# A second layer norm spread over three engines: mean and 1/sigma on ScalarE, the product with 1 + cb on GpSimd, the sum and the largest value on VectorE one tile later

## The chip, the cores and the metric

The kernel runs on the eight cores of one Trainium2 chip, the same program on each, with one sequence of the batch of eight per core; the cores exchange nothing. A time is the device time of the slowest core in microseconds (us). Each core has five engines with queues of their own, served in order: TensorE (PE) for matrix products, VectorE (DVE), ScalarE (ACT), GpSimd (POOL) and SyncE (SP), which here issues DMAs. An instruction that waits for a semaphore holds up all that stands behind it in its queue.

## The reference, cut to what matters

One block: a modulated layer norm, attention with 16 heads, a gated residual, a second modulated layer norm, and a ternary feed-forward product on activations that are quantised row by row. The last stage, which the change touches, computes:

```python
x = x + ga * attention(...)                    # the output projection ends here
h = layernorm(x) * (1 + cb) + sb               # layernorm: (x - m) / sqrt(v + 1e-5)
# in the feed-forward part, with w ternary (OUT_F x IN_F):
act_scale = 127.0 / max(max(abs(h), axis=-1, keepdims=True), 1e-05)
h_dq = clip(round(h * act_scale), -128, 127) / act_scale
x = x + gb * (einsum('bsi,oi->bso', h_dq, w * weight_scale) + bias)
```

A sequence has 2048 rows of 1024 float32 values; cb, sb, ga and gb are vectors of 1024 that a row of `c` gives.

## The kernel before, in words

The program is written engine by engine: the order of each engine's queue is the order of the code in its block, and counting semaphores (`s_...` between engines, `d_...` for DMAs) tie the queues together. There is no scheduler. The stages are: modulation vectors and first layer norm, keys, queries and values, attention (64 rounds, in which TensorE and ScalarE's exponentials alternate), and the last stage.

In the last stage rows are taken in 16 tiles of 128 rows (`NT = 16`). For a tile k:

- TensorE multiplies the attention output with the output weights (L960, 16 matmuls into two PSUM banks; from the third tile on it waits for x1 of tile k-2, L956), and four turns later runs the feed-forward product of tile k-4 (L976, 16 matmuls), which needs the transposed quantised rows `qT` and the epilogue of the tile two before (L973).
- VectorE's turn k (L716 to L759): x1 = product + x, with the row sums as a by-product (L722); the feed-forward epilogue of tile k-5, which adds the second residual (L729); m, m squared and the variance from the sums (L734 to L738, 128x1 each); the quantising scale of tile k-1 from its largest value (L743 to L746); then for tile k the three whole-row passes hr = (x1 - m) * (1 + cb) (L752), hr = hr * r + sb (L755) and the largest absolute value (L758).
- ScalarE's turn k (L450 to L472): the squares of x1 with their row sums (L455), r = exp(-0.5 * ln(v + eps)) (L458, L460); then for tile k-1 z = hr * scale + a constant whose addition rounds (L468), and q = z less the constant, in bfloat16 (L471).
- GpSimd adds gbias to x1 (L366), once hr no longer needs x1.
- SyncE's turn k issues the load of x for tile k+4 (L267), the store of finished tile k-5 (L272) and the DMA transpose of q of tile k-1 (L279).

hr has three buffers, x1 seven, q and z two, `qT` and x four.

Of the kernel before, what the change touches and what calls it, by code (L numbers as in the profile page):

```python
# [8 lines left out]
AF = mybir.ActivationFunctionType  # L9
ALU = mybir.AluOpType  # L10
AX = mybir.AxisListType

D = 1024
S = 2048
NT = S // 128
# [9 lines left out]
def build_nc():  # L25
# [35 lines left out]
    hr = sb("hr", [128, 3, D], F32, 112)  # L61
# [55 lines left out]
    sh = small("sh", [128, NT], F32)  # L117
# [61 lines left out]
    s_ma, s_mp, s_me = sem("ma"), sem("mp"), sem("me")  # L179
    s_tn, s_wo, s_row = sem("tn"), sem("wo"), sem("row")  # L180

    s_wop, s_x1, s_q2, s_v3, s_r3 = sem("wop"), sem("x1"), sem("q2"), sem("v3"), sem("r3")
    s_u, s_as, s_z, s_q, s_xg = sem("u"), sem("as"), sem("z"), sem("q"), sem("xg")
    s_ffp, s_out, s_h2, s_am = sem("ffp"), sem("out"), sem("h2"), sem("am")
# [25 lines left out]
    with nc.Block() as blk:  # L210
# [73 lines left out]
        @blk.gpsimd  # L284
        def _(g):
            g.dma_start(gcol[:, :], g_h.rearrange("o (k p) -> p (o k)", p=128),
                         allow_slow_non_contiguous=True).then_inc(d_gb, 16)
            g.dma_start(bcol[:, :], be_h.rearrange("o (k p) -> p (o k)", p=128),
                         allow_slow_non_contiguous=True).then_inc(d_gb, 16)
            g.dma_start(wsb[:, :], ws_h.partition_broadcast(128)).then_inc(d_ws, 16)  # L290

            def load_qk(p):
                for w, wh in enumerate((wq_h, wk_h)):
                    g.dma_start(wqk[:, p % 2, w, :, :],
                                wh[:, p * 128:(p + 1) * 128].rearrange("(k r) c -> r k c", r=128)
                                ).then_inc(d_qk[p % 2], 16)


            g.memset(vt0[:, :, :, 64:128], 1.0)
            g.wait_ge(s_acc, 10)  # L300
            load_qk(0)
            for i in range(8, NT):
                if i == 12:
                    g.wait_ge(s_acc, 16)
                g.dma_start(xt[i][:, :], x_h[i * 128:(i + 1) * 128, :]).then_inc(d_x[i], 16)
            g.dma_start(wv[:, :, :], wv_h[:, 0:512].rearrange("(k r) c -> r k c", r=128)
                        ).then_inc(d_v[0], 16)
            g.dma_start(wv2[:, :, :], wv_h[:, 512:1024].rearrange("(k r) c -> r k c", r=128)
                        ).then_inc(d_v[1], 16)
            g.wait_ge(s_y, 6)  # L310
            g.memset(vt1[:, :, :, 64:128], 1.0).then_inc(s_one, 1)
            g.wait_ge(s_y, 12)
            load_qk(1)

            def mod_load(part, kc, n):
                if n >= 2:
                    g.wait_ge(s_ma, n - 1)
                g.dma_start(wst2[:, n % 2, :],  # L318
                            wm_h[kc * 128:(kc + 1) * 128, part * D:(part + 1) * D]
                            ).then_inc(d_m[n % 2], 16)  # L320

            def guard_root(e):

                c = 4 * (e // 4 % 2) + e % 4
                g.wait_ge(s_g, e + 1)
                if e > 0:
                    g.wait_ge(s_nb, e)
                g.tensor_tensor(gsq[:, :], gpr[:, :], halfc[:, :], ALU.pow).then_inc(s_gs, 1)  # L328
                g.wait_ge(s_gs, e + 1)
                g.tensor_scalar(negB[:, c:c + 1], gsq[:, :], -0.125, None, ALU.mult  # L330
                                ).then_inc(s_nb, 1)

            g.wait_ge(s_const, 1)
            guard_root(0)
            guard_root(1)
            for h in range(59):
                if h > 0 and unit(h - 1) is not None:
                    w, up, ub = unit(h - 1)
                    if w == 0:
                        guard_root(4 * up + ub)  # L340
                if h == 32:

                    g.wait_ge(s_vl, 20)
                    g.dma_start(gbias[:, :], fb_h.partition_broadcast(128)).then_inc(d_fb, 16)
                if h == 34:
                    g.wait_ge(s_pv, 256)
                    for b in range(2):
                        g.dma_start(pk[:, b, :], pk_h[b * 128:(b + 1) * 128, :]).then_inc(d_pk, 16)
                if h + 2 in PARTW:
                    n, kc, _ = PARTW[h + 2]  # L350
                    mod_load(PART[n][0], kc, 8 * n + kc)
                if h % 8 == 3 and h < 48:

                    g.wait_ge(s_fp, h - 1)
                    load_qk(h // 8 + 2)

            g.wait_ge(s_fe, 58)
            for kc in range(8):
                if kc >= 4:
                    g.wait_ge(s_wo, kc - 3)  # L360
                g.dma_start(wos[:, kc % 4, :], wo_h[kc * 128:(kc + 1) * 128, :]
                            ).then_inc(d_wo[kc % 4], 16)

            for k in range(NT):
                g.wait_ge(s_h2, k + 1)
                g.tensor_tensor(x1[:, k % 7, :], x1[:, k % 7, :], gbias[:, :], ALU.add  # L366
                                ).then_inc(s_xg, 1)

        @blk.scalar
        def _(a):  # L370
# [79 lines left out]
            for k in range(NT + 1):  # L450
                if k < NT:
                    a.wait_ge(s_x1, k + 1)
                    if k >= 2:
                        a.wait_ge(s_q2, k - 1)
                    a.activation(jkb[:, k % 2, :], x1[:, k % 7, :], AF.Square,  # L455
                                 accum_out=ssq[:, k:k + 1]).then_inc(s_q2, 1)
                    a.wait_ge(s_v3, k + 1)
                    a.activation(lv2[:, k:k + 1], va2[:, k:k + 1], AF.Ln, bias=epsc[:, 0:1])  # L458
                    a.drain()
                    a.activation(r2[:, k:k + 1], lv2[:, k:k + 1], AF.Exp, scale=-0.5  # L460
                                 ).then_inc(s_r3, 1)
                if k >= 1:
                    i = k - 1
                    a.wait_ge(s_as, i + 1)
                    if i >= 2:
                        a.wait_ge(s_q, i - 1)
                        a.wait_ge(d_qt[(i - 2) % 4], 16 * ((i - 2) // 4 + 1))
                    a.activation(zr[:, i % 2, :], hr[:, i % 3, :], AF.Identity,  # L468
                                 bias=magc[:, 0:1], scale=asc[:, i:i + 1]).then_inc(s_z, 1)
                    a.wait_ge(s_z, i + 1)  # L470
                    a.activation(q8[:, i % 2, :], zr[:, i % 2, :], AF.Identity,  # L471
                                 bias=nmagc[:, 0:1]).then_inc(s_q, 1)  # L472

        @blk.vector
        def _(v):
# [240 lines left out]
            for k in range(NT + 5):  # L716
# [14 lines left out]
                if k < NT:  # L731
                    c = slice(k, k + 1)
                    v.wait_ge(s_q2, k + 1)
                    v.tensor_scalar(m2[:, c], sh[:, c], 1.0 / D, None, ALU.mult)  # L734
                    v.scalar_tensor_tensor(mm2[:, c], sh[:, c], 1.0 / D, sh[:, c],
                                           ALU.mult, ALU.mult)
                    v.drain()
                    v.tensor_scalar(va2[:, c], ssq[:, c], mm2[:, c], 1.0 / D,  # L738
                                    ALU.subtract, ALU.mult).then_inc(s_v3, 1)
                if 1 <= k <= NT:  # L740
                    c = slice(k - 1, k)
                    v.wait_ge(s_am, k)
                    v.tensor_scalar(arc[:, c], amx[:, c], 1e-5, 1.0 / 127.0, ALU.max, ALU.mult)  # L743
                    v.drain()
                    v.reciprocal(asc[:, c], arc[:, c]).then_inc(s_as, 1)
                    v.tensor_scalar(rsc[:, c], arc[:, c], wsb[:, 0:1], None, ALU.mult)  # L746
                if k < NT:
                    c = slice(k, k + 1)
                    v.wait_ge(s_r3, k + 1)
                    if k >= 3:  # L750
                        v.wait_ge(s_z, k - 2)
                    v.scalar_tensor_tensor(hr[:, k % 3, :], x1[:, k % 7, :], m2[:, c], cb1[:, :],  # L752
                                           ALU.subtract, ALU.mult).then_inc(s_u, 1)
                    v.wait_ge(s_u, k + 1)
                    v.scalar_tensor_tensor(hr[:, k % 3, :], hr[:, k % 3, :], r2[:, c], sbr[:, :],  # L755
                                           ALU.mult, ALU.add).then_inc(s_h2, 1)
                    v.wait_ge(s_h2, k + 1)
                    v.reduce_max(amx[:, c], hr[:, k % 3, :], AX.X, apply_absolute_value=True  # L758
                                 ).then_inc(s_am, 1)  # L759

        @blk.tensor
        def _(t):
# [251 lines left out]
```

## Time and profile before

| | |
|---|---|
| runs | 860.47 us median of 3 (859.38 to 867.7) |
| profiled execution | 857.77 us; its slowest core (core 5) has a span of 856.0 us |
| spans of the cores | 851.3 to 856.0 us, granted TensorE clock 0.962 to 0.968 |
| busy, share of the span | TensorE 86%, ScalarE 77%, VectorE 63%, GpSimd 14% |
| last stage | from the first L722 at 712.5 us to the last L729 at 851.5 us |
| its steps | 16 tiles, L722 from 712.5 to 831.5 us |

The share of busy time is a mean over the stages. Of the last stage the line view and the timeline tell more: a line of the line view has a group of instructions with its durations and its first and last start; a line of the timeline has one instruction, or several alike in a row, and in brackets how long its engine was idle before it and which instruction ended that. An idle engine costs something only where the chain of waits runs through it.

### The profile page before, as it was taken

Reading aid. Unit: us, or ns where it says so; the run is one execution under the profiler, and the core shown is the slowest. Engines: PE = TensorE matmul, PEld = TensorE weight load, DVE = VectorE, ACT = ScalarE, POOL = GpSimd, SP = SyncE. Lnnn points to the kernel's source line nnn. Section 1 sums busy time; section 2 is a strip of 40 time slices with the busy share of each in tenths; the row PEclk is TensorE's granted clock in tenths of the full one; section 3 lists DMA queues with packets and bytes.
Section 4 is the critical chain, followed back from the end, with each engine's and each line's share of the span. In section 5 each row is a group of like instructions: output and inputs, shape, how many; then the busy total and the mean of one; then the engine's idle time right before and its main releaser. Section 6 shows DMA issues by size and latency. Waiting matters only on the chain.

```text
span 856.0 us, 12486 instructions; the slowest of 8 cores (851.3 to 856.0 us)
## 1 busy us (share of the span) xinstructions
PE 740.1 (86%) x3552; PEld 261.9 (31%) x3552; DVE 537.5 (63%) x947; ACT 656.7 (77%) x724; POOL 121.2 (14%) x158
## 2 busy tenths in 40 slices
PE   0850797999999999999999999999999878879877
PEld 0320343333333323333223232323232223334322
DVE  6176843445555446666676767667665546688885
ACT  1015783799999999999988899999999993545542
POOL 2030100110010011111012012002000201332231
PEclk9985898999999999999999999999999999989998
DMA  7999343030020024234226224344210441445644
GB/s 219 304 279 154 50 69 77 12 36 7 17 32 13 16 62 84 84 93 84 78 71 129 60 69 83 69 78 90 80 42 13 168 127 50 111 137 175 157 87 172
DMA packets 85251, 79.99 MB, mean 93 GB/s; under 512 B 63296, under 2 KB 71488, under 8 KB 85184
## 3 DMA queue, kind: packets, MB, share of 16 engines
q1 hardware_dynamic: 59024, 46.16, 21.5%
q0 software_dynamic: 26160, 33.04, 17.2%
q8 instruction: 30, 0.49, 0.2%
q14 instruction: 37, 0.30, 0.1%
HBM read 60.31 MB, written 8.39 MB: 80 GB/s over the span
## 4 chain that ended last, share of the span: by engine, by line
PE 64%; DVE 13%; DMA 7%; ACT 6%; issue 6%; DVEq 1%; SPq 1%; ACTq 0%; POOL 0%; POOLq 0%
PE PS L842 26%; PE PS L832 15%; PE PS L862 11%; DMA x2T<-yr 3%; PE PS L872 3%; DVE hr L752 2%; DVE hr L755 2%; DVE x L722 2%; PE PS L768 2%; ACT jkb L455 2%; DMA wst<-wmod 2%; PE PS L883 2%; DMA xt<-x 2%; PE PS L791 1%; ACT pr L447 1%
## 5 line engine op out<-in xcount | busy, mean ns | idle before, releaser
L447 ACT ACTIVATE pr<-PS,negB 128x1024 bf16<-128x1024 f32 x512 | 529.2, 1120 | 28.9 <-PE PS L833 22.6
L842 PE MATMUL PS<-pr,vt 128*128 128x512 bf16 x1024 | 255.1, 382 | 0.2 <-DVE nq L644 0.2
L842 PEld LDWEIGHTS PS<-pr,vt 128*128 128x128 bf16 x1024 | 86.8, 98 | 152.4 <-issue 76.7
L862 PE MATMUL PS<-x2T,wqk 128*128 128x512 bf16 x464 | 128.8, 380 | 0.6 <-DVE vt L632 0.6
L585 DVE COPY ot<-PS 64x512 f32<-64x512 f32 x64 | 44.1, 688 | 119.5 <-PE PS L842 119.1
L832 PE MATMUL PS<-q_sw,k_sw 64*128 64x512 bf16 x256 | 77.2, 382 | 5.4 <-ACT pr L447 5.4
L832 PE MATMUL PS<-q_st,k_st 64*128 64x512 bf16 x256 | 77.1, 380 | 4.6 <-ACT pr L447 3.7
L833 PE MATMUL PS<-q_st,k_st 64*128 64x512 bf16 x256 | 77.4, 383 | 0.0
L833 PE MATMUL PS<-q_sw,k_sw 64*128 64x512 bf16 x256 | 77.3, 381 | 0.0
L976 PE MATMUL PS<-wtf,qT 128*128 128x512 bf16 x256 | 61.0, 395 | 17.9 <-DVE x L729 17.9
L960 PE MATMUL PS<-wop,attn 128*128 128x512 bf16 x256 | 59.0, 386 | 7.0 <-DVE x L722 7.0
L328 POOL TENSOR_TENSOR gsq<-gpr,halfc 128x1 f32<-128x1 f32 x32 | 18.2, 569 | 327.0 <-DVE gpr L574 326.9
L862 PEld LDWEIGHTS PS<-x2T,wqk 128*128 128x128 bf16 x464 | 40.2, 97 | 59.7 <-issue 25.5
L455 ACT ACTIVATE jkb<-x 128x1024 bf16<-128x1024 f32 x16 | 16.9, 1057 | 54.2 <-DVE x L722 54.2
L366 POOL TENSOR_TENSOR x<-x,gbias 128x1024 f32<-128x1024 f32 x16 | 37.7, 2354 | 119.1 <-DVE hr L755 119.1
L791 PE MATMUL PS<-x2T,wqk 128*128 128x512 bf16 x48 | 15.8, 498 | 42.4 <-DVE x2T L514 42.4
L768 PE MATMUL PS<-wst,scb 128*128 128x512 f32 x64 | 29.6, 625 | 24.5 <-DMA wst<-wmod 24.5
L586 DVE STREAM_TRANSPOSE rt<-PS 64x512 f32<-64x512 f32 x64 | 45.7, 714 | 0.9
L780 PE MATMUL PS<-wv,x2T 128*128 128x512 bf16 x192 | 43.0, 379 | 0.0
L976 PEld LDWEIGHTS PS<-wtf,qT 128*128 128x128 bf16 x256 | 25.1, 101 | 53.2 <-issue 27.6
L318 POOL DMA_DIRECT2D wst<-wmod x32 | 19.5, 610 | 147.9 <-DVE macc L612 119.3
L960 PEld LDWEIGHTS PS<-wop,attn 128*128 128x128 bf16 x256 | 25.1, 99 | 39.3 <-issue 10.8
(120 smaller groups left out, 802.5 us busy)
## 6 DMA issues: line engine op xcount, KB each, us to landing
wst<-wmod POOLq DMA_DIRECT2D x32, 512.0 KB, 3.9
wst<-wmod SPq DMA_DIRECT2D x16, 512.0 KB, 19.5
xr<-x SPq DMA_DIRECT2D x16, 512.0 KB, 3.5
out<-x SPq DMA_DIRECT2D x16, 512.0 KB, 3.4
xt<-x SPq DMA_DIRECT2D x8, 512.0 KB, 12.8
xt<-x POOLq DMA_DIRECT2D x8, 512.0 KB, 12.8
q_sw<-q_st SPq DMA_DIRECT2D x64, 64.0 KB, 2.0
wos<-wo POOLq DMA_DIRECT2D x8, 512.0 KB, 5.0
```

The costliest lines, as they stand in the source:

```text
L366: g.tensor_tensor(x1[:, k % 7, :], x1[:, k % 7, :], gbias[:, :], ALU.add).then_inc(s_xg, 1)
L447: a.activation(pr[:, s % 7, :], bank2(2 * (s % 3)), AF.Exp, bias=negB[:, 4 * (p % 2) + qb:4 * (p % 2) + qb + 1], scale=0.125).then_inc(s_e ...
L585: v.tensor_copy(ot[val, o, :], PS[val, 6, :])
L586: v.transpose(rt[val, o, :], PS[den, 6, :]).then_inc(s_o, 1)
L768: ins = t.matmul(PS[:, 2 * (n // 8) + c, :], scb[:, n % 8, :], wst[n % 12][:, c * 512:(c + 1) * 512], start=(n % 8 == 0), stop=(n % 8 == 7))
L780: ins = t.matmul(PS[:, bank, :], x2T[:, k, i * 128:(i + 1) * 128], wvh[:, k, :], start=(k == 0), stop=(k == FC - 1))
L832: t.matmul(PS[:, b, :], ke, qe, start=True, stop=True)
L833: t.matmul(PS[:, b + 1, :], ko, qo, start=True, stop=True, tile_position=(64, 0)).then_inc(s_qk, 1)
L842: ins = t.matmul(PS[:, 6, :], vt[:, j + 8 * h, p % 4, m], pr[:, s % 7, c], start=(j == 0 and h == 0), stop=(j == 7 and h == 1))
L862: ins = t.matmul(PS[:, 7, :], wqk[:, up % 2, w, k, :], x2T[:, k, ub * 512:(ub + 1) * 512], start=(k == 0), stop=(k == 7))
L960: ins = t.matmul(PS[:, 2 * (k % 2) + c, :], attn[:, d, k * 128:(k + 1) * 128], wop[:, d, c * 512:(c + 1) * 512], start=(d == 0), stop=(d = ...
L976: ins = t.matmul(PS[:, 4 + 2 * (i % 2) + c, :], qT[:, i % 4, f, :], wtf[:, f, c * 512:(c + 1) * 512], start=(f == 0), stop=(f == FC - 1))
```

## The change

The first of the three whole-row passes of VectorE is split up: ScalarE computes hr = r * x1 - r * m in one pass (Identity with a scale and a bias per row, as it stands in the first layer norm), GpSimd multiplies by 1 + cb, and VectorE adds sb. For ScalarE's bias VectorE computes nm2 = -m * r, 128x1. VectorE's sum, the largest value and the quantising scale of tile k-1 now stand at the end of VectorE's turn k, behind nm2 of tile k. GpSimd's product stands ahead of its gbias sum, and both now follow ScalarE's pass. TensorE's and SyncE's queues are as before.

```diff
 # gpsimd
             for k in range(NT):
-                g.wait_ge(s_h2, k + 1)
+                g.wait_ge(s_u, k + 1)
+                g.tensor_tensor(hr[:, k % 3, :], hr[:, k % 3, :], cb1[:, :], ALU.mult
+                                ).then_inc(s_hc, 1)
                 g.tensor_tensor(x1[:, k % 7, :], x1[:, k % 7, :], gbias[:, :], ALU.add
                                 ).then_inc(s_xg, 1)
 # scalar, after r2 (L460)
+                    a.wait_ge(s_n3, k + 1)
+                    if k >= 3:
+                        a.wait_ge(s_z, k - 2)
+                    a.activation(hr[:, k % 3, :], x1[:, k % 7, :], AF.Identity,
+                                 bias=nm2[:, k:k + 1], scale=r2[:, k:k + 1]).then_inc(s_u, 1)
 # vector, after the variance (L739)
+                if k < NT:
+                    v.wait_ge(s_r3, k + 1)
+                    v.scalar_tensor_tensor(nm2[:, c], sh[:, c], -1.0 / D, r2[:, c],
+                                           ALU.mult, ALU.mult).then_inc(s_n3, 1)
                 if 1 <= k <= NT:
                     c = slice(k - 1, k)
+                    v.wait_ge(s_hc, k)
+                    v.tensor_tensor(hr[:, (k - 1) % 3, :], hr[:, (k - 1) % 3, :], sbr[:, :], ALU.add
+                                    ).then_inc(s_h2, 1)
+                    v.wait_ge(s_h2, k)
+                    v.reduce_max(amx[:, c], hr[:, (k - 1) % 3, :], AX.X, apply_absolute_value=True
+                                 ).then_inc(s_am, 1)
                     v.wait_ge(s_am, k)
                     v.tensor_scalar(arc[:, c], amx[:, c], 1e-5, 1.0 / 127.0, ALU.max, ALU.mult)
                     v.drain()
                     v.reciprocal(asc[:, c], arc[:, c]).then_inc(s_as, 1)
                     v.tensor_scalar(rsc[:, c], arc[:, c], wsb[:, 0:1], None, ALU.mult)
-                if k < NT:
-                    c = slice(k, k + 1)
-                    v.wait_ge(s_r3, k + 1)
-                    if k >= 3:
-                        v.wait_ge(s_z, k - 2)
-                    v.scalar_tensor_tensor(hr[:, k % 3, :], x1[:, k % 7, :], m2[:, c], cb1[:, :],
-                                           ALU.subtract, ALU.mult).then_inc(s_u, 1)
-                    v.wait_ge(s_u, k + 1)
-                    v.scalar_tensor_tensor(hr[:, k % 3, :], hr[:, k % 3, :], r2[:, c], sbr[:, :],
-                                           ALU.mult, ALU.add).then_inc(s_h2, 1)
-                    v.wait_ge(s_h2, k + 1)
-                    v.reduce_max(amx[:, c], hr[:, k % 3, :], AX.X, apply_absolute_value=True
-                                 ).then_inc(s_am, 1)
```

ScalarE's queue in one turn of the last stage, with the semaphores that an instruction waits for; x_79 is x1, q_74 is q8. First before, then changed:

```order
L455 ACTIVATE jkb,ssq<-x_79 128x1024 [waits s_x1,s_q2]
L458 ACTIVATE lv_135<-va_134,epsc 128x1 [waits s_v3]
L460 ACTIVATE r_136<-lv_135 128x1
L468 ACTIVATE zr<-hr,magc,asc 128x1024 [waits s_as,s_q,s_d_qt0]
L471 ACTIVATE q_74<-zr,nmagc 128x1024 [waits s_z]
```

```order
L458 ACTIVATE jkb,ssq<-x_79 128x1024 [waits s_x1,s_q2]
L461 ACTIVATE lv_135<-va_134,epsc 128x1 [waits s_v3]
L463 ACTIVATE r_136<-lv_135 128x1
L468 ACTIVATE hr<-x_79,nm_137,r_136 128x1024 [waits s_n3,s_z]
L476 ACTIVATE zr<-hr,magc,asc 128x1024 [waits s_as,s_q,s_d_qt0]
L479 ACTIVATE q_74<-zr,nmagc 128x1024 [waits s_z]
```

The pass that writes hr has come between the root and z; the next turn's squares stand behind q in both.

VectorE's queue in one turn, before and then changed (m_132, mm_133, va_134 are m, its square and the variance, sh the row sums, nm_137 is nm2):

```order
L722 SCALAR_TENSOR_TENSOR x_79,sh<-PS,xr 128x1024 [waits s_wop,s_d_xr3,s_d_st0]
L729 SCALAR_TENSOR_TENSOR x_79<-PS,rsc,x_79 128x1024 [waits s_ffp,s_xg]
L734 TENSOR_SCALAR m_132<-sh 128x1 [waits s_q2]
L735 SCALAR_TENSOR_TENSOR mm_133<-sh 128x1
L738 TENSOR_SCALAR va_134<-ssq,mm_133 128x1
L743 TENSOR_SCALAR arc<-amx 128x1 [waits s_am]
L745 RECIPROCAL asc<-arc 128x1
L746 TENSOR_SCALAR rsc<-arc,wsb 128x1
L752 SCALAR_TENSOR_TENSOR hr<-x_79,m_132,cb_108 128x1024 [waits s_r3,s_z]
L755 SCALAR_TENSOR_TENSOR hr<-hr,r_136,sbr 128x1024 [waits s_u]
L758 TENSOR_REDUCE amx<-hr 128x1 [waits s_h2]
```

```order
L730 SCALAR_TENSOR_TENSOR x_79,sh<-PS,xr 128x1024 [waits s_wop,s_d_xr3,s_d_st0]
L737 SCALAR_TENSOR_TENSOR x_79<-PS,rsc,x_79 128x1024 [waits s_ffp,s_xg]
L742 TENSOR_SCALAR m_132<-sh 128x1 [waits s_q2]
L743 SCALAR_TENSOR_TENSOR mm_133<-sh 128x1
L746 TENSOR_SCALAR va_134<-ssq,mm_133 128x1
L750 SCALAR_TENSOR_TENSOR nm_137<-sh,r_136 128x1 [waits s_r3]
L755 TENSOR_TENSOR hr<-hr,sbr 128x1024 [waits s_hc]
L758 TENSOR_REDUCE amx<-hr 128x1 [waits s_h2]
L761 TENSOR_SCALAR arc<-amx 128x1 [waits s_am]
L763 RECIPROCAL asc<-arc 128x1
L764 TENSOR_SCALAR rsc<-arc,wsb 128x1
```

Three whole-row passes for tile k have become two for tile k-1, and the scale's three small operations have moved behind them.

## Rows read from the trace of the kernel before

**Rows 1.** Line view, L722: durations in ns (least, median, most), first and last start.

```profile
L722 DVE SCALAR_TENSOR_TENSOR x<-PS,xr x16: 1214/1215/1217, 712.5 to 831.5; 128x1024 f32<-128x1024 f32 x16
```

**Rows 2.** Timeline, 768 to 778 us, one tile: start, duration, instruction, [idle before, releaser].

```profile
768.12 1.22 DVE L722 SCALAR_TENSOR_TENSOR x<-PS,xr 128x1024 f32<-128x1024 f32 x1
...
769.49 1.06 ACT L455 ACTIVATE jkb<-x 128x1024 bf16<-128x1024 f32 x1 [2.98 <-DVE x L722]
...
770.75 0.15 DVE L734 TENSOR_SCALAR m<-sh 128x1 f32<-128x1 f32 x1 [0.21 <-ACT jkb L455]
...
771.05 0.21 DVE L738 TENSOR_SCALAR va<-ssq,mm 128x1 f32<-128x1 f32 x1
771.18 0.14 DVE L743 TENSOR_SCALAR arc<-amx 128x1 f32<-128x1 f32 x1
771.36 0.29 ACT L458 ACTIVATE lv<-va,epsc 128x1 f32<-128x1 f32 x1 [0.71 <-DVE va L738]
771.40 0.16 DVE L745 RECIPROCAL asc<-arc 128x1 f32<-128x1 f32 x1
...
771.92 1.24 ACT L468 ACTIVATE zr<-hr,magc,asc 128x1024 f32<-128x1024 f32 x1
772.09 1.29 DVE L752 SCALAR_TENSOR_TENSOR hr<-x,m,cb 128x1024 f32<-128x1024 f32 x1 [0.42 <-ACT r L460]
...
773.48 1.28 DVE L755 SCALAR_TENSOR_TENSOR hr<-hr,r,sbr 128x1024 f32<-128x1024 f32 x1
...
774.87 1.22 DVE L758 TENSOR_REDUCE amx<-hr 128x1 f32<-128x1024 f32 x1
774.91 2.36 POOL L366 TENSOR_TENSOR x<-x,gbias 128x1024 f32<-128x1024 f32 x1 [5.52 <-DVE hr L755]
776.00 1.22 DVE L722 SCALAR_TENSOR_TENSOR x<-PS,xr 128x1024 f32<-128x1024 f32 x1
```

**Rows 3.** The page's group of ScalarE's exponentials, and eight of them in the timeline.

```profile
L447 ACT ACTIVATE pr<-PS,negB 128x1024 bf16<-128x1024 f32 x512 | 529.2, 1120 | 28.9 <-PE PS L833 22.6
...
699.00 8.20 ACT L447 ACTIVATE pr<-PS,negB 128x1024 bf16<-128x1024 f32 x8
```

**Rows 4.** Timeline of VectorE, tile 0: its first pass of hr.

```profile
716.37 1.28 DVE L752 SCALAR_TENSOR_TENSOR hr<-x,m,cb 128x1024 f32<-128x1024 f32 x1 [0.77 <-ACT r L460]
```

**Rows 5.** Line view, L682, VectorE's 128x1024 float32 product in the attention stage.

```profile
L682 DVE TENSOR_TENSOR gbias<-gbias,row x1: 1220/1220/1220, 462.0 to 462.0; 128x1024 f32<-128x1024 f32 x1
```

**Rows 6.** Line view of GpSimd's descriptor issues (L318), and one in the timeline beside VectorE.

```profile
L318 POOL DMA_DIRECT2D wst<-wmod x32: 527/600/997, 306.5 to 623.4; - x32
...
583.99 0.99 POOL L318 DMA_DIRECT2D wst<-wmod  x1 [3.35 <-DVE macc L608]
584.11 0.75 DVE L704 TENSOR_SCALAR tern<-enc,gbc 128x1024 bf16<-128x1024 int32 x1
```

**Rows 7.** Timeline of the end, from the last reciprocal on; the last L729 ends the stage.

```profile
840.75 0.16 DVE L745 RECIPROCAL asc<-arc 128x1 f32<-128x1 f32 x1
840.77 10.52 PE L976 MATMUL PS<-wtf,qT 128*128 128x512 bf16 x48 [1.53 <-DVE x L729]
...
840.96 1.28 DVE L729 SCALAR_TENSOR_TENSOR x<-PS,rsc,x 128x1024 f32<-128x1024 f32 x1
841.12 1.24 ACT L468 ACTIVATE zr<-hr,magc,asc 128x1024 f32<-128x1024 f32 x1 [3.38 <-DVE asc L745]
842.46 1.15 ACT L471 ACTIVATE q<-zr,nmagc 128x1024 bf16<-128x1024 f32 x1
843.74 1.22 SPq L279 DMA_TRANSPOSE qT<-q  x1
...
851.46 1.28 DVE L729 SCALAR_TENSOR_TENSOR x<-PS,rsc,x 128x1024 f32<-128x1024 f32 x1 [2.17 <-PE PS L976]
```

**Rows 8.** Line view of the transposes (L279): from issue to landing.

```profile
DMA to landing us min/median/max: 3.0/3.1/4.1
```

**Rows 9.** Timeline of TensorE, the group of matmuls ahead of the last three.

```profile
834.03 5.21 PE L976 MATMUL PS<-wtf,qT 128*128 128x512 bf16 x16 [4.27 <-DVE x L729]
```

More of the change, by code:

```diff
@@ L180, in build_nc @@
     s_tn, s_wo, s_row = sem("tn"), sem("wo"), sem("row")
+    s_hc, s_n3 = sem("hc"), sem("n3")
     s_wop, s_x1, s_q2, s_v3, s_r3 = sem("wop"), sem("x1"), sem("q2"), sem("v3"), sem("r3")
```

## The prediction

> **What bounds the kernel now.** I read the page first, and there the chain that ended last. Before the last stage it runs through TensorE; in the last stage, from the first sum L722 at 712.5 us on, it alternates between VectorE and ScalarE, so TensorE's high busy share says nothing about this stage. The line view gives the stage's clock: L722 runs once a tile, 16 times from 712.5 to 831.5 us, or 118.9/15 = 7.93 us a tile [rows 1]. The timeline of one tile shows what fills this. VectorE makes x1 (L722), waits for ScalarE's square (L455), forms the variance, waits again for Ln and Exp, then makes three whole-row passes, L752, L755 and L758, back to back, and only then begins the next tile: 776.00 - 768.12 = 7.88 us [rows 2]. The other 0.05 us a tile are scattered stalls. ScalarE's two quantising passes, L468 and L471, stand beside VectorE's three passes and are through before the next square is due: they cost nothing [rows 2]. GpSimd's gbias sum (2.36 us, once a tile) is off the chain too. The reader is to see one loop over two engines: VectorE is idle while ScalarE works on the root and ScalarE while VectorE works on hr.
>
> **The change, step by step.** It takes two 1.28 us passes from VectorE, gives it one sum of two tensors, adds one 128x1 product (nm2), one ScalarE pass and one GpSimd pass a tile. What decides is the order: VectorE now reaches the largest value of tile k-1 at the end of its turn k, and ScalarE's queue stands Square(k), Ln, Exp, hr(k), z(k-1), q(k-1), Square(k+1). z(k-1) waits for the reciprocal of that largest value, and Square(k+1) is queued behind z and q. So every tile closes a serial loop, from one tile's reciprocal to the next one's (lines are those of the kernel before):
>
> - reciprocal to z 0.37 and z to q 1.34 [rows 7];
> - q to the next Square: q lasts 1.15 [rows 7]; queued ScalarE passes start closer than they last (8 exponentials of the same width, 1.12 each, in 8.20 us, [rows 3]), so 1.05 (ends 1.00 and 1.20);
> - Square to the variance 770.75 - 769.49 = 1.26, variance 0.30, to Ln 0.31, Ln to VectorE's next operation 0.73 [rows 2];
> - nm2 0.10, an estimate: two such small operations fill the 0.21 from reciprocal to the next pass in [rows 7];
> - the sum, in VectorE's only other 128x1024 float32 tensor_tensor 1.22 [rows 5], and the largest value 1.22; a pass that waits for the one ahead starts 0.11 after its end (L755 to L758: 1.39 for 1.28, [rows 2]), so 1.33 twice;
> - to the reciprocal 0.22 [rows 2].
>
> Together 8.34 us, against 7.88: **+0.46 a tile**. The freed VectorE passes buy nothing, since VectorE now waits for a square that starts late: x1(k+1) is ready 0.21 + 1.37 = 1.58 after the reciprocal, ScalarE is free for it only after 0.37 + 1.34 + 1.05 = 2.76. The FF epilogue (L729, 1.28) fits in this wait. The hr pass on ScalarE (1.24 as L468, [rows 2]) starts some 0.33 after nm2, as z 0.37 after the reciprocal, and is over 1.6 after it; z is released only 0.10 + 1.33 + 1.33 + 0.22 + 0.37 = 3.35 after it. GpSimd's product, 2.36, follows hr by 0.15 [rows 2] and ends about 4.2 us after nm2; VectorE wants it 8.34 + 0.10 after the same nm2, so it is covered by 4 us. TensorE, the queue of SyncE and the x1 and qT buffers have a period or more to spare.
>
> Start. Turn 0 has no hr work left on VectorE, so x1(1) starts at 716.47 instead of 720.30: nm2(0) takes the place of L752 at 716.37 [rows 4], and TensorE makes the products of tiles 0 and 1 without waiting for VectorE (L956): tile 0's are there at 712.5 [rows 1], tile 1's 3.5 later [rows 7]. But hr(0) on ScalarE (716.70 to 717.94), GpSimd (718.09 to 720.44) and a hand-over of 0.15 put the first sum at 720.6, nm2(1) being done by then as well, and the first reciprocal at 723.48. The head start of turn 0 is used up by tile 0's longer way to its scale.
>
> End. Reciprocal 14 is at 723.48 + 14 x 8.34 = 840.24. Turn 16 has FF epilogue 11 (0.21 and about 1.2), then sum, largest value, reciprocal of tile 15 at 844.5; q(15) at 846.2 instead of 842.46, its transpose is issued 1.28 later and lands 3.1 after that, at 850.6 [rows 7, 8]. The last 16 matmuls (10.52/3 = 3.5) now wait for this, not for the 32 ahead of them, and the last epilogue starts at 854.3 instead of 851.46: **+2.8**. The stalls of 0.05 x 15 I expect again: +3.6.
>
> One cost is in no row: in this kernel no VectorE pass with two tensors in SBUF ever stands beside a GpSimd pass. Now two do. GpSimd goes from the product straight to the gbias sum, 2.36 us, and at tile 0 and at tile 15 VectorE's sum is released at just that moment; in between it comes some 2 us after GpSimd's second pass ended (6.4 after nm2, against 8.4). Nearest rows: L758 and L722 stand beside L366 and keep 1.22 [rows 1, 2], which gives 0; but a GpSimd descriptor issue, 0.60 in the median, took 0.99 when VectorE's L704 ran beside it, and ended 0.12 after that pass did [rows 6], which gives a wait for the other's whole pass: about 2.3 at the first tile and 2.1 at the last, 4.4 together. L758 and L722 read one SBUF tensor in 1.22; L704 reads 1024 elements in 0.75, and the new sum two tensors in 1.22: by what it draws it is nearer to L704. I take the 4.4 and keep 0 as the other end. The Trainium skill, "SBUF — State Buffer", section "Who interferes with whom", says that a VectorE instruction with two SBUF inputs contends with a GpSimd instruction that reads SBUF, and that whichever starts first holds the port pair for its whole length; by it the sum is 868.5, without it 864.1. The trace agrees for L704, with VectorE first; GpSimd first is shown by no row here.
>
> **Sum**: 857.77 us of the profiled execution (span 856.0 and 1.8 around it) + 2.8 + 0.8 + 4.4 = 865.8; it stood 2.7 below the median of the runs, 860.47, so as a median 868.5 us, 0.9% slower.
>
> **Rivals.**
> 1. No hold between VectorE and GpSimd: 868.5 - 4.4 = 864.1. For it L758 and L722 beside L366; against it L704. Chance 0.25.
> 2. Faster: ScalarE's queue does not gate. If Square(k+1) began when x1(k+1) is ready, the loop would be VectorE's own: 1.37 + 1.26 + 0.30 + 0.31 + 0.73 + 0.10 + 1.33 + 1.33 + 0.22 + 0.21 = 7.16, 1.18 less a tile, 16.5 in 14 tiles: 868.5 - 16.5 = 852. This needs z and q through within 1.58 - 0.37 = 1.2 us; they last 1.24 and 1.15. Or the hr chain might be short enough for z to go out a turn earlier, which the wait on the reciprocal excludes. Chance 0.04.
> 3. GpSimd becomes the bound: its two passes end 6.4 after nm2, and VectorE's next operation with two SBUF operands, the squared mean, comes about 0.7 later. Should each GpSimd pass be stretched by a VectorE pass beside it, by over 0.35 each, every tile pays the rest; at 0.6 us each 0.5 x 14 = 7: 875. Against it: L366 keeps 2.36 beside L758 and L722, the very passes that stand there. Chance 0.06.
> 4. TensorE's clock: matmuls after an idle 4.27 us took 5.21 for 16 instead of 3.5 [rows 9]; TensorE will idle 1.2 a tile instead of 0.8, and some 2 us ahead of each of the last groups. If the last group or two run so: +1.7 to +3.4, up to 872. Chance 0.07.
>
> Forecast 0.56, something unseen 0.02. **Range 862 to 874**: it reaches down to the case without a hold with 0.15 us a tile less (2.1), and up past the clock case; within the forecast alone, with the bounds of the queued start and 0.1 us a tile either way, 866.5 to 871. A measurement of this kernel tells about 1% from no change, so the line lies at 869.1, close above the forecast: of its 0.56 I put 0.21 beyond, of rivals 3 and 4 0.11 together, 0.01 of the rest. Slower by over 1% 0.33, within 1% 0.63, faster 0.04.
>
> **What would show it.** Of the changed kernel: x1 once in 8.3 to 8.4 us; ScalarE's Square released by its own queue (q just ahead, no idle time), where now it waits 2.98 for L722; VectorE's idle time ahead of the variance near 1.3 us; no wait of the sum for GpSimd in the middle tiles; the first and the last sum lasting or starting some 2 us late; the last 16 matmuls released by the transpose. A period under 7.9, or a Square that still waits for x1, would make the forecast wrong.

## The result, and the profile after

The changed kernel is slower by 0.9%: 864.88 us (median of 20 runs) against 859.09 of the kernel before in the same series, a ratio of 1.0087 with a 95% interval of 1.0052 to 1.0122. That ratio is of mean times, without the runs in which one die was clearly slower than the other, and so it isn't that of the two medians, 1.0067. Forecast were 868.5 against 860.47, a ratio of 1.0093.

The last stage, from the first x1 to the last epilogue, is the better measure. Before it took 851.46 - 712.51 = 138.95 us [rows 1, 7], and 138.9 to 139.0 on all eight cores. In the changed kernel the eight cores take 145.4 to 147.2; up to the last x1 they agree within 0.2 us, and the spread is behind it (24.2 to 25.8), where the last matmuls don't run alike from core to core. In the line view of the changed kernel, on two cores of the profiled execution (x1 and the last epilogue; durations in ns, first and last start):

```profile
core 2 of [0, 1, 2, 3, 4, 5, 6, 7], span 873.5 us
L730 DVE SCALAR_TENSOR_TENSOR x<-PS,xr x16: 1218/1224/1226, 723.0 to 844.4; 128x1024 f32<-128x1024 f32 x16
L737 DVE SCALAR_TENSOR_TENSOR x<-PS,rsc,x x16: 1276/1278/1284, 762.5 to 869.0; 128x1024 f32<-128x1024 f32 x16
...
core 4 of [0, 1, 2, 3, 4, 5, 6, 7], span 862.4 us
L730 DVE SCALAR_TENSOR_TENSOR x<-PS,xr x16: 1217/1225/1226, 711.8 to 833.1; 128x1024 f32<-128x1024 f32 x16
L737 DVE SCALAR_TENSOR_TENSOR x<-PS,rsc,x x16: 1274/1280/1284, 751.3 to 857.8; 128x1024 f32<-128x1024 f32 x16
```

Both stages last 146.0 us. (Core 2 comes to the last stage 11.2 us later than core 4, hence its longer span; the stage itself does not differ.) The 7.05 us more come from three places. Up to the third x1 it is 2.4 shorter, 13.2 instead of 15.6; the 13 steps from there on take 108.2 instead of 103.4 (a quiet one 8.26 instead of 7.88); from the last x1 to the last epilogue 24.6 instead of 20.0. So -2.4 + 4.8 + 4.6.

One step, from one reciprocal to the next, in the timeline of the changed kernel (start, duration, instruction, idle time before it and releaser):

```profile
844.13 0.17 DVE L763 RECIPROCAL asc<-arc 128x1 f32<-128x1 f32 x1
...
844.40 1.23 DVE L730 SCALAR_TENSOR_TENSOR x<-PS,xr 128x1024 f32<-128x1024 f32 x1
844.50 1.24 ACT L476 ACTIVATE zr<-hr,magc,asc 128x1024 f32<-128x1024 f32 x1 [1.80 <-DVE asc L763]
845.13 2.36 POOL L369 TENSOR_TENSOR x<-x,gbias 128x1024 f32<-128x1024 f32 x1
...
845.55 1.28 DVE L737 SCALAR_TENSOR_TENSOR x<-PS,rsc,x 128x1024 f32<-128x1024 f32 x1
845.83 1.15 ACT L479 ACTIVATE q<-zr,nmagc 128x1024 bf16<-128x1024 f32 x1
846.89 1.04 ACT L458 ACTIVATE jkb<-x 128x1024 bf16<-128x1024 f32 x1
...
848.12 0.15 DVE L742 TENSOR_SCALAR m<-sh 128x1 f32<-128x1 f32 x1 [1.29 <-ACT jkb L458]
...
848.73 0.29 ACT L461 ACTIVATE lv<-va,epsc 128x1 f32<-128x1 f32 x1 [0.71 <-DVE va L746]
...
849.40 0.16 DVE L750 SCALAR_TENSOR_TENSOR nm<-sh,r 128x1 f32<-128x1 f32 x1 [0.76 <-ACT r L463]
849.50 1.23 DVE L755 TENSOR_TENSOR hr<-hr,sbr 128x1024 f32<-128x1024 f32 x1
849.71 1.24 ACT L468 ACTIVATE hr<-x,nm,r 128x1024 f32<-128x1024 f32 x1 [0.41 <-DVE nm L750]
850.83 1.22 DVE L758 TENSOR_REDUCE amx<-hr 128x1 f32<-128x1024 f32 x1
...
852.39 0.16 DVE L763 RECIPROCAL asc<-arc 128x1 f32<-128x1 f32 x1
```

It reads as a chain without a gap: the square (L458) has no idle time ahead of it, it follows q directly, 2.76 us after the reciprocal, where before it waited 2.98 for x1 [rows 2]; VectorE waits 1.29 for that square. ScalarE's hr and GpSimd's product stand beside it.

The first turns and the end show the other term:

```profile
728.53 2.35 POOL L367 TENSOR_TENSOR hr<-hr,cb 128x1024 f32<-128x1024 f32 x1 [35.50 <-ACT hr L468]
...
729.71 1.19 DVE L743 SCALAR_TENSOR_TENSOR mm<-sh 128x1 f32<-128x1 f32 x1
730.84 2.35 POOL L369 TENSOR_TENSOR x<-x,gbias 128x1024 f32<-128x1024 f32 x1
...
731.95 1.25 DVE L750 SCALAR_TENSOR_TENSOR nm<-sh,r 128x1 f32<-128x1 f32 x1 [0.76 <-ACT r L463]
733.12 1.21 DVE L755 TENSOR_TENSOR hr<-hr,sbr 128x1024 f32<-128x1024 f32 x1
...
853.40 2.35 POOL L369 TENSOR_TENSOR x<-x,gbias 128x1024 f32<-128x1024 f32 x1
...
853.81 3.02 DVE L755 TENSOR_TENSOR hr<-hr,sbr 128x1024 f32<-128x1024 f32 x1
...
860.13 8.71 PE L981 MATMUL PS<-wtf,qT 128*128 128x512 bf16 x32 [2.49 <-DVE x L737]
...
861.47 1.23 SPq L280 DMA_TRANSPOSE qT<-q  x1
...
869.02 1.28 DVE L737 SCALAR_TENSOR_TENSOR x<-PS,rsc,x 128x1024 f32<-128x1024 f32 x1 [2.17 <-PE PS L981]
```

At the start two operations on 128x1, which take 0.15 elsewhere, last 1.19 and 1.25 and end with GpSimd's passes (730.90 and 730.88; 733.20 and 733.19). At the end the sum lasts 3.02 instead of 1.23 and ends 1.1 after GpSimd's pass did, which is about its own length. The last 32 matmuls took 8.71 us; at the rate of [rows 7] they take 7.0. The granted TensorE clock was 0.50 from 860.13 to 863.40, the lower of its two levels (1.2 GHz), and 1.00 after that.

Not every core has this. On core 3 of the same execution the first 16 of these matmuls, after the same idle time, ran at a granted clock of 1.00, and the last 16 waited for their transpose:

```profile
core 3 of [0, 1, 2, 3, 4, 5, 6, 7], span 870.2 us
857.16 3.61 PE L981 MATMUL PS<-wtf,qT 128*128 128x512 bf16 x16 [2.50 <-DVE x L737]
...
861.80 3.61 PE L981 MATMUL PS<-wtf,qT 128*128 128x512 bf16 x16 [1.03 <-DMA qT<-q]
```

From the last x1 to the last epilogue cores 3 and 5, which are alike in this, take 24.2 us, and cores 2, 4, 6 and 7 24.6 to 24.7. On cores 0 and 1 (25.8 and 24.9) groups of 16 took 4.36 at a granted clock of 0.81.

### The profile page after: what moved, and what is told of

Same layout as the page of the kernel before. It is cut to its first block, busy times and chain, and to the rows that moved or that the text cites. A ratio compares the mean times of both kernels' runs of the same rounds, so it can differ in the third digit from the quotient of the medians.

```text
span 873.5 us, 12534 instructions; the slowest of 8 cores (856.7 to 873.5 us)
## 1 busy us (share of the span) xinstructions
PE 760.7 (87%) x3552; PEld 266.9 (31%) x3552; DVE 524.5 (60%) x947; ACT 676.3 (77%) x740; POOL 158.2 (18%) x174
## 4 chain that ended last, share of the span: by engine, by line
PE 70%; DVE 10%; ACT 7%; issue 5%; DMA 4%; DVEq 1%; SPq 1%; ACTq 1%
PE PS L847 26%; PE PS L837 15%; PE PS L867 11%; PE PS L785 5%; PE PS L773 4%; PE PS L877 2%; DVE hr L755 2%; DVE amx L758 2%; ACT jkb L458 2%; ACT zr L476 2%; DMA wst<-wmod 2%; DMA x2T<-yr 2%; PE PS L888 2%; PE PS L796 2%; ACT pr L450 1%
## 5 line engine op out<-in xcount | busy, mean ns | idle before, releaser
L847 PE MATMUL PS<-pr,vt 128*128 128x512 bf16 x1024 | 258.5, 386 | 0.4 <-DVE nq L652 0.4
L837 PE MATMUL PS<-q_sw,k_sw 64*128 64x512 bf16 x256 | 78.4, 387 | 5.2 <-ACT pr L450 5.2
L837 PE MATMUL PS<-q_st,k_st 64*128 64x512 bf16 x256 | 77.8, 384 | 4.2 <-ACT pr L450 3.7
L838 PE MATMUL PS<-q_st,k_st 64*128 64x512 bf16 x256 | 78.5, 387 | 0.0
L838 PE MATMUL PS<-q_sw,k_sw 64*128 64x512 bf16 x256 | 78.0, 385 | 0.0
L773 PE MATMUL PS<-wst,scb 128*128 128x512 f32 x64 | 34.3, 707 | 24.1 <-DMA wst<-wmod 24.1
L367 POOL TENSOR_TENSOR hr<-hr,cb 128x1024 f32<-128x1024 f32 x16 | 37.7, 2356 | 87.9 <-ACT hr L468 87.9
L785 PE MATMUL PS<-wv,x2T 128*128 128x512 bf16 x192 | 52.0, 437 | 0.0
L476 ACT ACTIVATE zr<-hr,magc,asc 128x1024 f32<-128x1024 f32 x16 | 19.9, 1242 | 30.8 <-DVE asc L763 30.8
```

Source lines behind the costliest of these rows:

```text
L773: ins = t.matmul(PS[:, 2 * (n // 8) + c, :], scb[:, n % 8, :], wst[n % 12][:, c * 512:(c + 1) * 512], start=(n % 8 == 0), stop=(n % 8 == 7))
L785: ins = t.matmul(PS[:, bank, :], x2T[:, k, i * 128:(i + 1) * 128], wvh[:, k, :], start=(k == 0), stop=(k == FC - 1))
L837: t.matmul(PS[:, b, :], ke, qe, start=True, stop=True)
L838: t.matmul(PS[:, b + 1, :], ko, qo, start=True, stop=True, tile_position=(64, 0)).then_inc(s_qk, 1)
L847: ins = t.matmul(PS[:, 6, :], vt[:, j + 8 * h, p % 4, m], pr[:, s % 7, c], start=(j == 0 and h == 0), stop=(j == 7 and h == 1))
```

## The experiments

All start from the changed kernel. "Stage" is as above, on the slowest core of the profiled execution: 139.0 before, 146.0 changed. Experiments 2, 4 and 5 were run once each and are read by the stage alone.

**1. z and q one turn later.**

```diff
-            for k in range(NT + 1):            # scalar
+            for k in range(NT + 2):
 ...
-                if k >= 1:
-                    i = k - 1
+                if k >= 2:
+                    i = k - 2
                     a.wait_ge(s_as, i + 1)
# and on SyncE the transpose of tile k - 2 instead of k - 1
```

> The changed kernel with z and q of a tile one turn later on ScalarE (and their transpose one turn later on SyncE), so that the next tile's squares no longer stand behind them. In the changed kernel a step (x1 to x1) takes 8.26 us and the stage (first x1 to last epilogue) 146.0; before 7.88 and 139.0. Theory (ScalarE's queue closes the loop): the square starts when x1 is ready, the step falls by the 1.1 us that it was late, to about 7.05, unless GpSimd holds VectorE: the squared mean (two SBUF operands) would then come 5.8 us after nm2 while GpSimd's two passes end 6.35 after it, so with the hold the step is about 7.6, the stage about 136.5, and the squared mean lasts 0.5 us longer in every tile. Rival (the chain hr on ScalarE, product on GpSimd, sum on VectorE sets the step): the step stays at 8.2 and the stage at 146.

Measured: ratio to the kernel before 0.9943 (0.9925 to 0.9962), stage 133.3, quiet steps 7.45. The serial loop through ScalarE's queue is the cause of the longer step; undone, the same split of the work makes the kernel faster than before. The step is between the two values of the theory, because the hold is there but shorter than worked out:

```profile
760.59 0.16 DVE L750 SCALAR_TENSOR_TENSOR nm<-sh,r 128x1 f32<-128x1 f32 x1 [0.76 <-ACT r L463]
...
764.61 2.35 POOL L369 TENSOR_TENSOR x<-x,gbias 128x1024 f32<-128x1024 f32 x1
...
765.23 1.06 ACT L458 ACTIVATE jkb<-x 128x1024 bf16<-128x1024 f32 x1 [0.72 <-DVE x L730]
...
766.56 0.42 DVE L743 SCALAR_TENSOR_TENSOR mm<-sh 128x1 f32<-128x1 f32 x1
```

The square waits for x1 again, and the squared mean lasts 0.42 instead of 0.15, to the end of GpSimd's pass (766.96 and 766.98), in every tile from the seventh on. It comes 5.97 us after nm2, not 5.8. The expectation's 7.05 was too low by its own terms: 8.26 less the 1.1 that the square was late is 7.16, and 7.45 less the 0.27 of the hold is 7.18.

**2. Squared mean and nm2 with one tensor.**

```diff
-  v.scalar_tensor_tensor(mm2[:, c], sh[:, c], 1.0 / D, sh[:, c], ALU.mult, ALU.mult)
+  v.tensor_scalar(mm2[:, c], sh[:, c], sh[:, c], 1.0 / D, ALU.mult, ALU.mult)
 ...
-  v.scalar_tensor_tensor(nm2[:, c], sh[:, c], -1.0 / D, r2[:, c], ALU.mult, ALU.mult)
+  v.tensor_scalar(nm2[:, c], sh[:, c], r2[:, c], -1.0 / D, ALU.mult, ALU.mult)
```

> The changed kernel with the squared mean and nm2 written as tensor_scalar, the second factor as a scalar per row, so that neither reads two tensors. Theory (VectorE is held by GpSimd only where an instruction reads two SBUF tensors): in the first turns these two operations, which lasted 1.19 and 1.25 us beside GpSimd's passes, fall to 0.2, and the sum of tile 0 takes the hold over: it lasts about 3.3 us instead of 1.2. Stage unchanged, 146.0 within 0.2. Rival (any VectorE instruction is held while GpSimd runs, or what lasts long is a wait for something else): the two keep 1.2 us.

Measured: the hold moved to the sum, as the theory had it.

```profile
719.13 0.20 DVE L743 TENSOR_SCALAR mm<-sh 128x1 f32<-128x1 f32 x1
...
720.31 2.35 POOL L369 TENSOR_TENSOR x<-x,gbias 128x1024 f32<-128x1024 f32 x1
720.39 0.21 DVE L749 TENSOR_SCALAR nm<-sh,r 128x1 f32<-128x1 f32 x1 [0.77 <-ACT r L463]
720.52 3.22 DVE L754 TENSOR_TENSOR hr<-hr,sbr 128x1024 f32<-128x1024 f32 x1
...
722.63 3.32 POOL L367 TENSOR_TENSOR hr<-hr,cb 128x1024 f32<-128x1024 f32 x1
```

What is held is the instruction that reads two SBUF tensors, not any VectorE instruction beside GpSimd: the two small ones run in 0.20 next to the same passes. The form of the instruction isn't the reason, though the edit changes it too: x1 and the epilogue (L730, L737) are scalar_tensor_tensor as well, with one of their tensors in PSUM (PS in the rows), and keep 1.23 and 1.28 beside gbias (844.40 and 845.55 beside 845.13, above). The next product of GpSimd in turn lasted 3.32 instead of 2.35; the sum ended 1.11 us into it. Stage 146.6, 0.6 above the changed kernel where at most 0.2 was expected: the one-tensor forms take 0.05 us more each, and the quiet step is 8.33.

**3. gbias after the sum, at every tile.**

```diff
                 g.tensor_tensor(hr[:, k % 3, :], hr[:, k % 3, :], cb1[:, :], ALU.mult
                                 ).then_inc(s_hc, 1)
+                g.wait_ge(s_h2, k + 1)
                 g.tensor_tensor(x1[:, k % 7, :], x1[:, k % 7, :], gbias[:, :], ALU.add
```

> The changed kernel with GpSimd's gbias sum of a tile waiting for VectorE's sum of that tile, so that the two no longer meet; no arithmetic is moved. Theory (hold): the last sum falls from 3.0 to 1.2 us, nm2 of tile 1 from 1.25 to 0.16; the squared mean of tile 1 stays held by the product of tile 0. Start 1.1 us shorter, end 1.8 us shorter, step unchanged at 8.26: stage 143.1. Rival (the long sum is its own cost, or GpSimd becomes late by the new wait): stage 146 or more.

Measured: stage 144.4 (144.4 to 145.0 on the eight cores), ratio 1.0074 (1.0060 to 1.0088). The start gained the 1.06 us, but the end nothing: the product of tile 15 was now queued behind the late gbias sum of tile 14, and the last sum, 1.23 us long again, waited for it. It ends 12.5 us after the last x1, as the held sum of the changed kernel does (12.4), and the end takes 24.2 or 24.7, as there, according to whether the last matmuls run at the full clock. The 0.4 by which the slowest core's end is shorter is that clock.

```profile
843.73 2.36 POOL L367 TENSOR_TENSOR hr<-hr,cb 128x1024 f32<-128x1024 f32 x1
...
846.18 1.23 DVE L756 TENSOR_TENSOR hr<-hr,sbr 128x1024 f32<-128x1024 f32 x1 [1.76 <-POOL hr L367]
...
855.38 3.61 PE L982 MATMUL PS<-wtf,qT 128*128 128x512 bf16 x16 [1.05 <-DMA qT<-q]
```

The expectation had forgotten what stands behind a new wait in GpSimd's queue.

**4. One more VectorE pass per tile.** A largest value of x1, used by nothing, `v.reduce_max(lv1[:, c], x1[:, k % 7, :], AX.X)` ahead of m.

> The changed kernel with one more VectorE pass per tile, a largest value of x1 of 1.22 us that nothing uses, behind the epilogue and ahead of m. Theory (VectorE waits 1.3 us there for a square that stands behind q in ScalarE's queue): the pass disappears in that wait, the step stays at 8.26 us within 0.1 and the stage at 146. Rival (VectorE's own passes set the step): every step grows by 1.1 to 1.3, the stage to about 164.

Measured: stage 146.4, quiet step 8.26 to 8.27. The 1.21 us pass vanished in the wait (VectorE's idle time ahead of m fell from 1.29 to 0.17):

```profile
794.42 1.21 DVE L742 TENSOR_REDUCE lv<-x 128x1 f32<-128x1024 f32 x1
795.79 0.15 DVE L744 TENSOR_SCALAR m<-sh 128x1 f32<-128x1 f32 x1 [0.17 <-ACT jkb L458]
```

In the changed kernel VectorE's time is free up to that amount, so the passes taken from it could buy nothing.

**5. No product.** GpSimd's product and its semaphore removed, VectorE's sum waits for ScalarE's hr (`s_u`).

> The changed kernel without GpSimd's product with 1 + cb (that part of the computation is left out): VectorE's sum waits for ScalarE's hr directly, GpSimd has only the gbias sum. Theory: the product is covered by 4 us, so the step stays at 8.26; only the ends gain, since gbias of tile 0 is over before the first sum (about 1.1) and that of tile 15 before the last (about 1.8): stage about 142.7. Rival (the longer way of hr over three engines sets the step): the step falls by up to 2.4 us, the stage to 115 or less.

Measured: stage 142.7, quiet step 8.26, second step 8.10, end 22.4. The longer way of hr over three engines costs nothing in the steps; the start gains 1.05, and the end 1.8 against those cores of the changed kernel on which the last matmuls ran at the full clock (24.2).

**6. The three edits of 1, 2 and 3 together.**

> The three edits together: z and q a turn later, squared mean and nm2 with one tensor each, gbias after the sum. Theory: nothing holds VectorE and the square starts when x1 is ready, so the step is VectorE's own loop, 7.05 to 7.2 us, start 2.1 and end 1.8 us shorter: stage 126 to 129 against 139.0 before, time about 1.3% under the kernel before. Rival (hr chain sets the step): stage about 142.

Measured: ratio 0.9898 (0.9880 to 0.9916), stage 129.2, just above what was expected, quiet steps 7.25. No operation is held any more. The step is the 7.18 of experiment 1 without its hold and the 0.07 that the small forms cost in experiment 2. The end, 23.2, has the late product of experiment 3.

**7. gbias after the sum at tiles 0 and 15 only.** As 3, under `if k in (0, NT - 1):`.

> The changed kernel with GpSimd's gbias sum waiting for VectorE's sum at tiles 0 and 15 only, so that the product of tile 15 is not queued behind a late gbias sum of tile 14, as it was when every tile waited (last sum idle 1.76 for the product). Theory (the hold costs at both ends): second step 8.1 instead of 9.15, last sum 1.2 instead of 3.0 us without a new wait, from the last x1 to the last epilogue 22.4 instead of 24.6: stage 142.7 against 146.0. Rival (the end is set by the last matmuls' clock and the transpose, not by the held sum): the end stays near 24.2, stage about 144.5.

Measured: stage 144.0 instead of 142.7, ratio 1.0049 (1.0028 to 1.0069). Second step 8.09 and end 22.3, as expected, so the held sum was worth 1.8 us there (24.2 on cores 3 and 5 of the changed kernel), and some 0.45 more the slow matmuls behind it on core 2, which the run no longer has. But the third step rose from 8.15 to 9.52: the late gbias of tile 0 delayed product and gbias of tile 1, and these held the squared mean of tile 2.

```profile
729.72 2.35 POOL L371 TENSOR_TENSOR x<-x,gbias 128x1024 f32<-128x1024 f32 x1
...
730.58 1.51 DVE L745 SCALAR_TENSOR_TENSOR mm<-sh 128x1 f32<-128x1 f32 x1
```

**8. As 6, with gbias waiting at tiles 0 and 15 only.**

> z and q a turn later, squared mean and nm2 with one tensor each, and gbias waiting for the sum at tiles 0 and 15 only. Theory: steps of 7.25 as when every gbias waited, and an end 1.7 us shorter since the last product is no longer queued behind a late gbias: stage about 127.5 against 129.2 there and 139.0 before, time about 1.2% under the kernel before. Rival: GpSimd's gbias beside VectorE costs again in every tile, the step returns to 7.45 and the stage to 132.

Measured: ratio 0.9902 (0.9885 to 0.9919), stage 129.1 instead of 127.5. Quiet steps 7.25, the end 1.1 instead of 1.7 shorter than in 6, and the third step 1.0 longer, by the same late gbias: here it is the sum of tile 1 that GpSimd holds, 2.22 us long.

**9. As 6, with gbias waiting at every tile but 14.**

> z and q a turn later, squared mean and nm2 with one tensor each, and gbias waiting for the sum of its tile at every tile but 14, so that the product of tile 15 isn't queued behind a late gbias sum and that of tile 1 isn't followed at once by one. Theory: the steps of the version in which every gbias waited (second step 7.1, third 7.2, then 7.25) and the end of the version in which only the edges waited (22.1 from the last x1 to the last epilogue): stage 128.1 against 129.2, 129.1 and 139.0 before, time 1.2% under the kernel before. Rival: the late steps aren't GpSimd's queue, and the third step or the end stays long: 129.1.

Measured: ratio 0.9884 (0.9867 to 0.9900), stage 128.3, third step 7.19, end 22.3. One sum is still held, that of tile 14 by its own gbias (2.17 us). It is the fastest of these versions, though 6, 8 and 9 are apart by less than their times can tell; only the stage separates them. The line view of x1 and the last epilogue, 844.5 - 716.1:

```profile
L732 DVE SCALAR_TENSOR_TENSOR x<-PS,xr x16: 1218/1224/1226, 716.1 to 822.2; 128x1024 f32<-128x1024 f32 x16
L739 DVE SCALAR_TENSOR_TENSOR x<-PS,rsc,x x16: 1278/1280/1284, 750.7 to 844.5; 128x1024 f32<-128x1024 f32 x16
```

## Why the prediction held, point by point

- **The loop through ScalarE's queue**: right, shown by 1 and 4. Predicted 8.34 a step, measured 8.26 quiet. From reciprocal to square it measured 2.76, as worked out. The terms that were too large are Ln to VectorE's next operation, 0.67 instead of 0.73, and the square to the next one, 1.23 instead of 1.26. With the stalls the 13 steps were forecast to grow by about 6 us and grew by 4.8.
- **The cover of hr on ScalarE and the product on GpSimd**: right, shown by 5.
- **The hold between VectorE and GpSimd**: right in kind and place, 2.3 and 2.1 forecast. At the end 1.8, by the sum's length in the changed kernel and in 7. At the start the second step is 9.15, and 7.12 where nothing is held and the step is otherwise of the same make (6), so 2.0. What the working did not name is that squared mean and nm2, 128x1 each, are held as well: they took the hold that was ascribed to the first sum. The choice between 0 and 4.4 came out right, but partly by luck, since [rows 6] were misread: GpSimd's issue begins first there (583.99 against 584.11), and L704 reads one tensor with a scalar per row. So the trace that was said to agree shows neither VectorE first nor two tensors. Beside a VectorE pass that does read two, the same issue lasts 0.53; the hold of [rows 6] may be another one. Nor was it so that no two-tensor pass stands beside GpSimd: L612 does, beside a GpSimd operation on 128x1, and keeps its 1.28, but that operation is too short to have shown a hold of 2 us. From the trace of the kernel before:

```profile
459.11 0.53 POOL L318 DMA_DIRECT2D wst<-wmod  x1
459.24 0.69 DVE L601 TENSOR_TENSOR attn<-ot,rt 128x512 bf16<-128x512 f32 x1
...
363.46 0.32 POOL L330 TENSOR_SCALAR negB<-gsq 128x1 f32<-128x1 f32 x1 [0.16 <-POOL gsq L328]
363.60 1.28 DVE L612 SCALAR_TENSOR_TENSOR macc<-wst,sc,macc 128x1024 f32<-128x1024 f32 x1
```

- **Start**: forecast 2.1 shorter with the hold, measured 2.4.
- **End**: what releases the last matmuls differs from core to core. They were to wait for the transpose. On cores 3 and 5 they do, and the end is 24.2, 4.2 more than before, where 4.3 was forecast. On core 2 they follow the 16 ahead of them, which began after 2.49 idle and ran slow, the clock of rival 4, at a price of some 0.45 us on the path instead of 1.7 to 3.4, because the transpose was nearly as late; there the end grew by 4.6. In 3, 5 and 7, on their slowest cores, those 16 ran in 3.61 and the transpose did release the last ones.
- **The sum**: forecast was a growth of 8.0 us. The stage grew by 7.05, and the difference is mainly the step's, 0.38 longer instead of 0.46. The medians of the runs are only 5.8 apart; why by less than the stage is not shown.
- **Rivals**: 1 (no hold) and 2 (the queue does not gate) fall by the rows above. 3 (GpSimd as the bound) did not occur, but its condition was near: with a step of 7.45 (experiment 1) the squared mean meets GpSimd's gbias in nearly every tile. 4 (the clock) occurred on cores 2, 4, 6 and 7, at the smaller price above.

## What to carry to other kernels

When work of tile k-1 is moved behind work of tile k on one engine, follow the result into the in-order queue that takes it next: here a free pass on VectorE was paid for with a square that had to wait behind the two passes that needed the late result. The remedy was to let the consumer lag by the same one tile, which turned 0.9% slower into 0.6% faster, and 1.2% with all but one of the holds removed. A wait put in to separate two engines delays all that is queued behind it (3, 7); check the next tile and the last one.

## What the runs showed of the hardware

An operation on one element per partition was stretched from 0.15 to 1.5 us by a GpSimd pass, if it took both factors as tensors, and was not if it took one as a scalar per row (0.20 us). GpSimd is held in turn: its 2.35 us product took 3.32 beside VectorE's sum. The Trainium skill, "SBUF — State Buffer", section "Who interferes with whom", says that a VectorE instruction with two SBUF inputs contends with a GpSimd instruction that reads SBUF and that the one to start first holds on for its whole length; the runs agree for either order, with 3.02 instead of 1.23 for the sum and 3.32 instead of 2.35 for the product.

In the changed kernel 16 matmuls took 3.61 us at a granted clock of 1.00 after 2.50 us of idle time on core 3, and on core 2, after 2.49, the first eight ran at 0.50 and the 32 took 1.7 us more than at full rate: idle time just ahead alone does not tell when TensorE runs slow. What does stays open.
